# Expert layers of a four-layer Perceiver kernel: a ring of four weight buffer pairs, first four pairs loaded beside the stage in front, programs written out

## The chip, the cores and the metric

The kernel runs on one core of a Trainium2 chip. The metric is device microseconds (us) for one execution of the whole program. Engines are named as in the profile: PE is the matrix engine (PEld its weight loads), DVE the vector engine, ACT the activation engine, POOL the general one, SP the engine that here issues every DMA. "SPq" in a row is an instruction of SP's queue.

## The reference, cut to what matters

Twelve stages are added to a residual of 128 tokens by 256 values: in each of four layers a cross attention over 12544 context rows, an attention or recurrence over the 128 tokens, and a feed-forward part. Three of the feed-forward parts are layers of experts, each with 1024 hidden units, and all experts are computed for all tokens:

```python
# L0 feed-forward: a shared expert and 8 routed ones, weighted by the two largest router probabilities (gelu)
# L1 feed-forward: the token is masked to its one chosen expert, biases are added for all
for i in range(num_experts):
    mask = (indices == i).astype(x.dtype)[..., None]
    xi = x * mask
    h = jax.nn.relu(xi @ W1[i] + b1[i])
    out = out + (h @ W2[i] + b2[i])
# L3 feed-forward: two experts chosen by a hash of the first two values of the token
y = jnp.maximum(x_flat @ W1e + b1e, 0.0) @ W2e + b2e
return (acc + w[:, None] * y, None)
```

Each expert has W1 of 256 by 1024 and W2 of 1024 by 256 in float32, 1 MB (1024 KB) each, so 8 experts are 16 MB and the nine of L0 are 18 MB.

## The kernel before, in words

The stages run one after the other. Each is a `Stage` object that owns its memory and semaphores; its exit clears the semaphores and holds a barrier of all engines (line 68), and inside it a `Block` gives each engine its own program. All DMAs are issued by SP in program order on one queue.

The stages in question are `l0_ffn` (tiles `l0f_*`), `l1_ffn` (`l1f_*`) and `l3_ffn` (`l3f_*`), and the stages in front of them `l0_attn` (`l0a_*`, through `mamba`), `l1_attn` (`l1a_*`) and `l3_attn` (`l3a_*`). An expert stage normalizes the tokens, turns them (`xT`), loads small tensors (biases, router) and then works through its experts. Per expert, `hidden` is 16 matmuls of 128 by 128 into the banks `ph` (each recorded as two passes, so x32), ACT applies the activation into `hT`, and `output` is 8 matmuls of 128 by 256 into `py` (x16), which DVE adds into `acc` with the expert's weight (in `l1_ffn` the sum stays in `py`). PE does `hidden` of expert e+1 before `output` of expert e.

There are two buffers each of `w1` and `w2`, and the experts run in hardware loops over pairs, with register counters and addresses. SP's loop (here `l3_ffn`, lines 281 to 289) waits, in this order, until `hidden` has released a `w1` buffer and until `output` has released the `w2` buffer:

```python
after(sp, S.counted(f"h{b}"), i)
sp.dma_start(w1[b][:, :, :], ...).then_inc(S.counted(f"w1_{b}"), 16)
after(sp, S.counted(f"y{b}"), i)
sp.dma_start(w2[b][:, :, :], ...).then_inc(S.counted(f"w2_{b}"), 16)
```

The order of DMAs at the start differs: `l1_ffn` and `l3_ffn` issue the small tensors first and then weights; `l0_ffn` issues the shared expert's two weights first (lines 2964, 2965), then its six small tensors, then the rest. In all three PE waits for all small tensors (semaphore `small`) before it turns the biases, and this stands ahead of the first `hidden` in its program. In `l1_ffn` DVE copies each expert's masked tokens from `xe` to `xv` (line 3195), and PE reads `xv`.

## Time and profile before

| what | value |
|---|---|
| time, median of 3 runs | 2797.53 us (2797.25 to 2800.36) |
| the profiled execution's own time | 2803.17 us |
| its span in the trace | 2801.4 us, 59202 instructions |
| PE busy | 2371.6 us (85%), DVE 1827.4 us (65%), ACT 1249.7 us (45%) |
| mean granted clock of PE | 0.919 of full speed |
| DMA | 416.39 MB, mean 149 GB/s |
| first instruction of `l0_attn`, `l0_ffn`, and of the stage behind | 912.96, 967.68, 1053.09 us |
| the same of `l1_attn`, `l1_ffn`, and behind | 1511.20, 1546.34, 1629.22 us |
| the same of `l3_attn`, `l3_ffn`, and the store of the result | 2708.43, 2726.59, 2799.27 us |

Times inside the trace count from the span's start. A row of the timeline says when a group of like instructions began, how long it took, on which engine and line, what it wrote and read, and in brackets how long the engine had been idle before it and what ended that. PE's clock is granted at 1.00 or 0.50 of full speed (2.4 or 1.2 GHz); a value between them in a window is a mix of the two.

### The profile page before, as it was taken

How to read it: one execution, taken by the hardware profiler on the slowest of the kernel's cores; microseconds unless marked ns; L12 is line 12 of the kernel's file. 1: busy time of each engine (PE TensorE's matmuls, PEld its weight loads, DVE VectorE, ACT ScalarE, POOL GpSimd, SP SyncE). 2: the span in 40 equal slices, each digit the busy share in tenths (PEclk: the TensorE clock that was granted, in tenths of full speed). 3: DMA queues.
4: the chain of work that ended last, by engine and by line, in shares of the span. 5: the costliest groups of instructions: out<-in, count | busy, mean ns of one | idle time of the engine just before them, and what ended most of it. 6: DMA issues, size and time to landing. Idle time of an engine off the chain costs nothing. (4 is left out here: it accounts for less than half of the span.)

```text
span 2801.4 us, 59202 instructions
## 1 busy us (share of the span) xinstructions
PE 2371.6 (85%) x22114; PEld 1473.7 (53%) x22114; DVE 1827.4 (65%) x3030; ACT 1249.7 (45%) x2010; POOL 509.9 (18%) x290
## 2 busy tenths in 40 slices
PE   3489997999997394999997889999996449999978
PEld 3334433666664381666665645555555325555547
DVE  7666666888887516666662157777775757777721
ACT  2145554333332435777775233333330445555542
POOL 0045553000000002000000026555551010000000
PEclk7599999999998795999998899999997668999989
DMA  7467786556662266767660532222220146767526
GB/s 235 165 228 244 237 262 223 138 164 177 178 171 98 74 222 175 169 161 171 153 155 14 197 131 93 92 92 92 96 87 24 56 113 148 162 147 163 137 67 233
DMA packets 255636, 416.39 MB, mean 149 GB/s; under 512 B 32177, under 2 KB 216855, under 8 KB 255355
## 3 DMA queue, kind: packets, MB, share of 16 engines
q1 hardware_dynamic: 255482, 414.17, 51.4%
q8 instruction: 119, 1.95, 0.3%
q14 instruction: 35, 0.28, 0.0%
HBM read 323.26 MB, written 90.85 MB: 148 GB/s over the span
## 5 line engine op out<-in xcount | busy, mean ns | idle before, releaser
L1480 DVE CUSTOM_DVE_ANT_0 l1x_junk<-l1x_pm,l1x_mrow,l1x_top 128x896 bf16<-128x896 f32 x224 | 247.1, 1148 | 117.2 <-PE l1x_pm L1634 105.4
L1480 DVE CUSTOM_DVE_ANT_0 l3x_junk<-l3x_pm,l3x_mrow,l3x_top 128x896 bf16<-128x896 f32 x224 | 246.1, 1148 | 90.6 <-PE l3x_pm L1634 90.1
L1562 ACT ACTIVATE l1x_prob<-l1x_ring,l1x_mask_col 128x512 f32<-128x512 f32 x392 | 247.8, 684 | 115.7 <-PE l1x_ring L1654 114.6
L1565 ACT ACTIVATE l3x_prob<-l3x_ring 128x512 f32<-128x512 f32 x392 | 213.1, 595 | 163.1 <-PE l3x_ring L1658 163.1
L1050 ACT ACTIVATE l0x_att_pt<-l0x_att_pt 128x1024 f32<-128x1024 f32 x99 | 104.7, 1058 | 261.8 <-DVE l0x_att_pt L989 261.8
L2392 POOL TENSOR_TENSOR l2x_gk<-l2x_f,l2x_ks 128x1024 f32<-128x1024 f32 x98 | 182.4, 1897 | 157.4 <-DVEq L2239 157.4
L2286 ACT ACTIVATE l2x_fsq<-l2x_f 128x1024 f32<-128x1024 f32 x98 | 103.6, 1057 | 213.1 <-DVE l2x_f L2214 212.9
L1094 PE MATMUL l0x_att_pv<-l0x_wv,l0x_att_vin 128*128 128x512 f32 x392 | 194.4, 618 | 1.3 <-DVE l0x_att_tops L977 1.3
L2313 PE MATMUL l2x_kf<-l2w_w,l2x_nin 128*128 128x512 f32 x392 | 172.1, 599 | 3.9 <-DVE l2x_f L2214 3.4
L2214 DVE TENSOR_TENSOR l2x_f<-l2x_kf,l2w_bias 128x1024 f32<-128x1024 f32 x98 | 120.0, 1224 | 84.9 <-PE l2x_kf L2313 72.9
L2313 PE MATMUL l2x_kf<-l2w_w,l2w_first 128*128 128x512 f32 x392 | 171.2, 597 | 0.0
L1654 PE MATMUL l3x_ring<-l3x_q_rows,l3x_kt 99*128 99x128 bf16 x1568 | 155.3, 222 | 0.1
L1658 PE MATMUL l3x_ring<-l3x_ident,l3x_mtile 128*128 128x512 bf16 x392 | 151.3, 386 | 0.0
L1654 PEld LDWEIGHTS l3x_ring<-l3x_q_rows,l3x_kt 99*128 99x128 bf16 x1568 | 106.1, 98 | 66.5 <-issue 34.7
L2354 PE MATMUL l2x_M<-l2x_gk,l2x_f 128*64 128x130 f32 x1568 | 134.3, 275 | 4.5 <-PE l2x_kf L2313 4.5
L989 DVE TENSOR_TENSOR l0x_att_pt<-l0x_att_ps,l0x_att_tops 128x1024 f32<-128x1024 f32 x99 | 121.0, 1222 | 26.0 <-PE l0x_att_ps L1111 24.8
L2313 PEld LDWEIGHTS l2x_kf<-l2w_w,l2x_nin 128*128 128x128 f32 x392 | 74.4, 191 | 97.0 <-issue 92.4
L1654 PE MATMUL l1x_ring<-l1x_q_rows,l1x_kt 99*128 99x128 bf16 x1568 | 122.4, 221 | 2.9 <-ACT l1x_prob L1562 0.2
L1701 PE MATMUL l3x_O<-l3x_prob,l3x_v 128*17 128x128 f32 x3136 | 124.6, 277 | 0.2 <-ACT l3x_prob L1565 0.2
L1701 PE MATMUL l1x_O<-l1x_prob,l1x_v 128*17 128x128 f32 x3136 | 123.8, 275 | 1.0 <-ACT l1x_prob L1562 0.6
L1144 PEld LDWEIGHTS l0x_O<-l0x_att_pt,l0x_att_v 128*64 128x64 f32 x1568 | 83.6, 136 | 75.4 <-issue 72.8
L2313 PEld LDWEIGHTS l2x_kf<-l2w_w,l2w_first 128*128 128x128 f32 x392 | 74.6, 191 | 92.4 <-issue 92.0
(694 smaller groups left out, 4893.5 us busy)
## 6 DMA issues: line engine op xcount, KB each, us to landing
l1x_kt<-scratch_KS SPq DMA_DIRECT2D x84, 448.0 KB, 9.2
l3x_kt<-scratch_KS SPq DMA_DIRECT2D x84, 448.0 KB, 9.0
scratch_KT<-l0x_max_kf SPq DMA_DIRECT2D x28, 896.0 KB, 6.9
l0x_att_kt<-scratch_KT SPq DMA_DIRECT2D x56, 448.0 KB, 7.5
scratch_KS<-l0x_side_kp SPq DMA_DIRECT2D x14, 1344.0 KB, 13.8
scratch_KS<-l2x_side_kp SPq DMA_DIRECT2D x14, 1344.0 KB, 5.8
l0f_w<-L_ffn_exp_w SPq DMA_DIRECT2D x16, 1024.0 KB, 7.1
l1f_w<-L_ffn_W SPq DMA_DIRECT2D x16, 1024.0 KB, 6.3
```

The source lines that it names most:

```text
L989: dve.tensor_tensor(pt[u][:, :, :], psc[u][:, :, :].rearrange("p a (b q) -> p (a b) q", q=P), tops[:, :, :], ALU.subtract).then_inc(sem(f" ...
L1094: last = pe.matmul(pv[vb][:, 0:heads * vd], vin[b][:, d, s * P:(s + 1) * P], w_v[:, d, :], start=(d == 0), stop=(d == DC - 1))
L1480: dve.tensor_tensor_reduce(junk[x % 2][:, :, :], pm[x % 2][:, :, 0:SPLIT], mrow[b][:, :].rearrange("p (s k) -> p s k", s=2), 1.0, top[1 - ...
L1562: ins = act.activation(into, scores, ACT.Exp, bias=R.mask_col[:, bass.ds(m * TILES + n // 4, 1)])
L1565: ins = act.activation(into, scores, ACT.Exp)
L1654: last = pe.matmul(bank[:, k * P:(k + 1) * P], kt[b][:, h, t * P:(t + 1) * P], q_rows[b][:, h, :], start=(k == 0), stop=(keyed and k == 3) ...
L1658: last = pe.matmul(bank[:, :].rearrange("p (k q) -> p k q", q=P), self.mtile[b][:, t * P:(t + 1) * P], R.ident16[:, :].unsqueeze(1).broadc ...
L1701: last = pe.matmul(O[32 * k:32 * k + 17, n % 4 * P:(n % 4 + 1) * P], v[b][:, n // 4, 4 * (n % 4) + k, :], pt[n % 4][:, k, :], start=False, ...
L2214: dve.tensor_tensor(f[b][:, t, :], pf[u][:, :, :].rearrange("p a n -> p (a n)"), bias[:, :], ALU.add).then_inc(S.counted(f"f{u}"), 1)
L2313: last = pe.matmul(pf[u][:, n, :], nin[b][:, c, t * P:(t + 1) * P], w[:, c, n * BANK:(n + 1) * BANK], start=(c == 0), stop=(c == DC - 1))
L2354: last = pe.matmul(pM[64 * g:64 * g + 64, pair // 2, upper(pair)], f[b][:, t, h * HD:h * HD + HALF], gk[b][:, t, h, :], start=False, stop= ...
L2392: pool.tensor_tensor(gk[b][:, t, :, 0:HD], f[b][:, t, :].rearrange("p (h d) -> p h d", h=H), ks[b][:, 2, t, :].unsqueeze(2).broadcast_to([ ...
```

## The change

A class `ExpertWeights` holds four buffer pairs per expert layer. Its memory is taken in the stage in front (`l0_attn`, `l1_attn`, `l3_attn`), and there SP issues the eight DMAs of the first four experts without any wait, behind that stage's own loads (in `l1_attn`, whose loads were issued long before, SP had no program until now). In the expert stage SP issues the small tensors, then the remaining pairs, each when the expert four before it has released its buffers. The loops over pairs of all engines become straight programs over the experts, and POOL's start of the counters goes. In `l1_ffn` PE reads `xe` itself and the copies to `xv` go. The weights' own stage is closed behind the expert stage, which adds one more set of semaphore clears and one more barrier; the early memory of `l1_attn` is closed behind `l1_ffn` instead of behind `l1_attn`. The buffers of `FoldedKeys` are taken earlier.

The diff, cut to its core (the same edits recur in the three expert stages):

```diff
+class ExpertWeights:
+
+
+    def __init__(self, nc, name, pairs, depth=4):
+        self.S, self.pairs, self.depth = Stage(nc, name + "w"), pairs, depth
+        self.w1 = [self.S.sb(f"w1_{k}", [P, DC, 1024]) for k in range(depth)]
+        self.w2 = [self.S.sb(f"w2_{k}", [P, 8, DIM]) for k in range(depth)]
+
+    def load(self, sp, e):
+        S, k = self.S, e % self.depth
+        first, second = self.pairs[e]
+        if e >= self.depth:
+            sp.wait_ge(S.sem("h"), e - self.depth + 1)
+        sp.dma_start(self.w1[k][:, :, :], by_rows(first)).then_inc(S.sem(f"w1_{k}"), 16)
+        if e >= self.depth:
+            sp.wait_ge(S.sem("y"), e - self.depth + 1)
+        sp.dma_start(self.w2[k][:, :, :], by_rows(second)).then_inc(S.sem(f"w2_{k}"), 16)
...
+    def early(self, sp):
+        for e in range(self.depth):
+            self.load(sp, e)
+
+    def rest(self, sp):
+        for e in range(self.depth, len(self.pairs)):
+            self.load(sp, e)
+
+    def hidden(self, pe, e, bank, x):
+        S, k, last = self.S, e % self.depth, None
+        pe.wait_ge(S.sem(f"w1_{k}"), 16 * (e // self.depth + 1))
+        if e >= 2:
+            pe.wait_ge(S.sem("hT"), e - 1)
+        for f in range(8):
+            for c in range(DC):
+                last = pe.matmul(bank[:, f // 4, (f % 4) * P:(f % 4 + 1) * P], self.w1[k][:, c, f * P:(f + 1) * P],
+                                 x(c), start=(c == 0), stop=(c == DC - 1))
+        last.then_inc(S.sem("h"), 1)
...
+    def activate(self, act, e, hT, bank, kind, bias):
+        S, last = self.S, None
+        act.wait_ge(S.sem("h"), e + 1)
+        if e >= 2:
...
+        for f in range(8):
+            last = act.activation(hT[:, f, :], bank[:, f // 4, (f % 4) * P:(f % 4 + 1) * P], kind, bias=bias(f))
+        last.then_inc(S.sem("hT"), 1)
...
+    def output(self, pe, e, hT, out, whole=True):
+        S, k, last = self.S, e % self.depth, None
+        pe.wait_ge(S.sem(f"w2_{k}"), 16 * (e // self.depth + 1))
+        pe.wait_ge(S.sem("hT"), e + 1)
...
+        if whole and e >= 2:
+            pe.wait_ge(S.sem("added"), e - 1)
+        for f in range(8):
+            last = pe.matmul(out, hT[:, f, :], self.w2[k][:, f, :], start=(whole and f == 0), stop=(whole and f == 7),
+                             skip_group_check=not whole)
+        last.then_inc(S.sem("y"), 1)
...
+    R.experts = ExpertWeights(nc, "l3f", [(A["L3_ffn_W1"][e], A["L3_ffn_W2"][e]) for e in range(8)])
...
                 for n, name in enumerate(("bq", "bk", "bv")):
                     loads(sp.dma_start(bias[:, n * DIM:(n + 1) * DIM],
                                        A[f"L3_attn_{name}"].partition_broadcast(P)))
+                R.experts.early(sp)
...
             def _(sp):
                 loads(sp.dma_start(b1r[:, :], A["L3_ffn_b1"].rearrange("e (f p) -> (e f) p", p=P)))
                 loads(sp.dma_start(b2[:, :], A["L3_ffn_b2"]))
-                with sp.Fori(0, E // 2) as i:
-                    for b in range(2):
-                        e = 2 * i + b
-                        after(sp, S.counted(f"h{b}"), i)
-                        sp.dma_start(w1[b][:, :, :], A["L3_ffn_W1"][bass.ds(e, 1)].rearrange(
-                            "e (c p) n -> p (e c) n", p=P)).then_inc(S.counted(f"w1_{b}"), 16)
-                        after(sp, S.counted(f"y{b}"), i)
-                        sp.dma_start(w2[b][:, :, :], A["L3_ffn_W2"][bass.ds(e, 1)].rearrange(
-                            "e (c p) n -> p (e c) n", p=P)).then_inc(S.counted(f"w2_{b}"), 16)
+                X.rest(sp)
...
-                with dve.Fori(0, E // 2) as i:
-                    for b in range(2):
-                        after(dve, S.counted(f"y{b}"), i + 1)
-                        after(dve, S.counted(f"added{1 - b}"), i + b)
-                        dve.scalar_tensor_tensor(acc[:, :], py[b][:, 0:DIM], wt[:, bass.ds(i * 2 + b, 1)],
-                                                 acc[:, :], ALU.mult, ALU.add).then_inc(
-                            S.counted(f"added{b}"), 1)
-                after(dve, S.counted("added1"), E // 2)
+                for e in range(E):
+                    dve.wait_ge(X.S.sem("y"), e + 1)
+                    if e:
+                        dve.wait_ge(X.S.sem("added"), e)
+                    dve.scalar_tensor_tensor(acc[:, :], py[e % 2][:, 0:DIM], wt[:, e:e + 1], acc[:, :], ALU.mult,
+                                             ALU.add).then_inc(X.S.sem("added"), 1)
+                dve.wait_ge(X.S.sem("added"), E)
                 dve.tensor_copy(R.x[:, :], acc[:, :])
...
                 pe.wait_ge(S.sem("n_xT"), 1)
-                hidden(0, 0)
+                X.hidden(pe, 0, ph[0], lambda c: xT[:, c, :])
                 pe.wait_ge(S.sem("weights_of_experts"), 1)
                 pe.wait_ge(S.sem("b1_ready"), 1)
                 pe.transpose(pm[0:E, P:2 * P], wt[:, :], R.ident[:, :]).then_inc(S.sem("we_turned"), 1)
                 pe.wait_ge(S.sem("weT_ready"), 1)
                 pe.matmul(pm[:, DIM:2 * DIM], weT[:, :], b2[:, :], start=True, stop=True).then_inc(
                     S.sem("b2_mixed"), 1)
-                run_ahead(pe, E // 2, hidden, lambda ahead, now: (hidden(*ahead), output(*now)), output,
-                          started=True)
-
...
+                for e in range(1, E):
+                    X.hidden(pe, e, ph[e % 2], lambda c: xT[:, c, :])
+                    X.output(pe, e - 1, hT[(e - 1) % 2], py[(e - 1) % 2][:, 0:DIM])
+                X.output(pe, E - 1, hT[(E - 1) % 2], py[(E - 1) % 2][:, 0:DIM])
+    X.S.__exit__(None, None, None)
...
-def mamba(nc, A, R, name, weights, selective):
...
                 loads(sp.dma_start(w_out[:, :, :], by_rows(A[weights["out"]])))
+                if experts is not None:
+                    experts.early(sp)
...
+    R.experts = ExpertWeights(nc, "l0f", [(A["L0_ffn_shared_w1"], A["L0_ffn_shared_w2"])] + [
+        (A["L0_ffn_exp_w1"][e], A["L0_ffn_exp_w2"][e]) for e in range(8)])
...
-    with E.S as S:
+    S = E.S
+    with ExitStack() as banks:
...
+        R.experts = X = ExpertWeights(nc, "l1f", [(A["L1_ffn_W1"][e], A["L1_ffn_W2"][e]) for e in range(8)])
         loads = Loads(S.sem("loads"))
         with S.nc.Block() as block:
+            @block.sync
+            def _(sp):
+                X.early(sp)
...
-        w1 = [S.sb(f"w1_{b}", [P, DC, FF]) for b in range(2)]
-        w2 = [S.sb(f"w2_{b}", [P, FC, DIM]) for b in range(2)]
...
-                sp.dma_start(w1[0][:, :, :], by_rows(A["L0_ffn_shared_w1"])).then_inc(S.counted("w1_0"), 16)
-                sp.dma_start(w2[0][:, :, :], by_rows(A["L0_ffn_shared_w2"])).then_inc(S.counted("w2_0"), 16)
                 loads(sp.dma_start(b1r[0:E * FC, :], A["L0_ffn_exp_b1"].rearrange("e (f p) -> (e f) p", p=P)))
...
                 loads(sp.dma_start(br[:, :], A["L0_ffn_router_b"].partition_broadcast(P)))
-                with sp.Fori(0, E // 2) as i:
-                    for b in (1, 0):
-                        e = i * 2 + (1 - b)
-                        after(sp, S.counted(f"h{b}"), i + (1 - b))
...
-                        after(sp, S.counted(f"y{b}"), i + (1 - b))
...
+                X.rest(sp)
...
-                after(pe, S.counted("w1_0"), 16)
-                hidden(pe, 0)
...
+                X.hidden(pe, 0, ph[0], lambda c: xT[:, c, :])
                 pe.wait_ge(S.sem("weights_of_experts"), 1)
                 pe.wait_ge(S.sem("b1_ready"), 1)
                 pe.transpose(pm[0:E, P:2 * P], wt[:, :], R.ident[:, :]).then_inc(S.sem("we_turned"), 1)
                 pe.wait_ge(S.sem("weT_ready"), 1)
                 pe.matmul(pm[:, DIM:2 * DIM], weT[:, :], b2[:, :], start=True, stop=True).then_inc(
                     S.sem("b2_mixed"), 1)
...
-                with pe.Fori(0, E // 2) as i:
-                    for b in (1, 0):
-                        after(pe, S.counted(f"w1_{b}"), (i + (2 - b)) * 16)
-                        after(pe, S.counted(f"hT{b}"), i + (1 - b))
-                        hidden(pe, b)
-                        finish(i, 1 - b)
-                finish(E // 2, 0)
...
+                for e in range(1, E + 1):
+                    X.hidden(pe, e, ph[e % 2], lambda c: xT[:, c, :])
+                    X.output(pe, e - 1, hT[(e - 1) % 2], py[(e - 1) % 2][:, 0:DIM])
+                X.output(pe, E, hT[E % 2], py[E % 2][:, 0:DIM])
+
+    X.S.__exit__(None, None, None)
...
+        self.bias, self.bb = S.sb("bias", [P, self.W]), S.sb("bb", [P, DC, P])
+        self.first = S.sb("first", [P, DC, CHUNK])
...
-    def more_memory(self):
-        S = self.S
-        self.bias, self.bb = S.sb("bias", [P, self.W]), S.sb("bb", [P, DC, P])
-        self.first = S.sb("first", [P, DC, CHUNK])
...
                 loads(sp.dma_start(b2[:, :], A["L1_ffn_b2"]))
                 loads(sp.dma_start(wr[:, :, :], by_rows(A["L1_ffn_Wr"])))
                 loads(sp.dma_start(br[:, :], A["L1_ffn_br"].partition_broadcast(P)))
-                with sp.Fori(0, E // 2) as i:
-                    for b in range(2):
...
+                X.rest(sp)
                 F.load_first(sp, R.nT.rearrange("c p (n k) -> n p c k", k=CHUNK)[0])
...
                 dve.sem_inc(S.sem("xe"), 1)
-                with dve.Fori(0, E // 2) as i:
-                    for b in range(2):
-                        after(dve, S.counted(f"h{b}"), i)
-                        dve.tensor_copy(xv[b][:, :, :], xe[:, bass.ds(i * 2 + b, 1)].squeeze(1)).then_inc(
-                            S.counted(f"xv{b}"), 1)
-                dve.wait_ge(S.sem("y"), 1)
+                dve.wait_ge(X.S.sem("y"), E)
                 dve.tensor_tensor(R.x[:, :], R.x[:, :], py[:, 0:DIM], ALU.add)
...
-                def hidden(b, i):
-                    after(pe, S.counted(f"w1_{b}"), (i + 1) * 16)
-                    after(pe, S.counted(f"xv{b}"), i + 1)
-                    after(pe, S.counted(f"hT{b}"), i)
...
-                run_ahead(pe, E // 2, hidden, lambda ahead, now: (hidden(*ahead), output(*now)), output)
-                for b in range(2):
-                    after(pe, S.counted(f"used{b}"), E // 2)
-                pe.sem_inc(S.sem("y"), 1)
+                pe.wait_ge(S.sem("xe"), 1)
+                for e in range(E):
+                    X.hidden(pe, e, ph[e % 2], lambda c: xe[:, e, c, :])
+                    if e:
+                        X.output(pe, e - 1, hT[(e - 1) % 2], py[:, 0:DIM], whole=False)
+                X.output(pe, E - 1, hT[(E - 1) % 2], py[:, 0:DIM], whole=False)
 
             @block.gpsimd
             def _(pool):
-                start_counts(pool, S)
                 F.gpsimd(pool)
+    X.S.__exit__(None, None, None)
+    R.early.S.__exit__(None, None, None)
```

## Rows read from the trace of the kernel before

**Rows 1.** Chain that ended last, in order of time: start us, us, what.
```profile
2748.10 7.60 DMA l3f_w<-L_ffn_W
...
2755.74 3.84 PE l3f_ph L359 x32
...
2778.90 7.44 DMA l3f_w<-L_ffn_W
```

**Rows 2.** Timeline of `l3_ffn`: starts of `hidden` on PEld, and SP's loads.
```profile
2740.21 3.65 PEld L359 LDWEIGHTS l3f_ph<-l3f_xT,l3f_w 128*128 128x128 f32 x32 [0.33 <-DMA l3f_w<-L_ffn_W]
...
2747.13 3.76 PEld L359 LDWEIGHTS l3f_ph<-l3f_xT,l3f_w 128*128 128x128 f32 x32
...
2747.53 0.37 SPq L288 DMA_DIRECT2D l3f_w<-L_ffn_W  x1
...
2786.39 3.65 PEld L359 LDWEIGHTS l3f_ph<-l3f_xT,l3f_w 128*128 128x128 f32 x32 [1.38 <-DMA l3f_w<-L_ffn_W]
```

**Rows 3.** Timeline of `l0_attn` and `l0_ffn`: a held issue, the start, and `hidden`.
```profile
915.64 2.21 SPq L2588 DMA_DIRECT2D l0a_w_out<-L_attn_W_out  x1
...
970.98 0.46 SPq L2971 DMA_DIRECT2D l0f_br<-L_ffn_router_b  x1
...
978.93 0.18 PEld L3041 LDWEIGHTS l0f_pm<-ident,l0f_b1r 72*128 72x128 f32 x1 [8.77 <-DMA l0f_br<-L_ffn_router_b]
...
987.06 3.65 PEld L2944 LDWEIGHTS l0f_ph<-l0f_xT,l0f_w 128*128 128x128 f32 x32 [0.33 <-issue]
...
1040.20 3.65 PEld L2944 LDWEIGHTS l0f_ph<-l0f_xT,l0f_w 128*128 128x128 f32 x32 [0.17 <-DMA l0f_w<-L_ffn_exp_w]
```

**Rows 4.** Timeline of `l1_ffn`: small loads, `xe`, `xv`, and `hidden`.
```profile
1547.89 0.47 SPq L3158 DMA_DIRECT2D l1f_br<-L_ffn_br  x1
...
1550.77 0.18 PEld L3220 LDWEIGHTS l1f_pb<-ident,l1f_b1r 64*128 64x128 f32 x1 [2.08 <-DMA l1f_br<-L_ffn_br]
...
1559.76 2.47 DVE L3188 TENSOR_TENSOR l1f_xe<-l1f_xT,l1f_pb 128x1024 f32<-128x1024 f32 x2 [4.10 <-PE l1f_pb L3230]
1562.68 1.37 DVE L3195 COPY l1f_xv<-l1f_xe 128x256 f32 x2 [0.45 <-DVE l1f_xe L3188]
1564.09 10.15 PEld L3242 LDWEIGHTS l1f_ph<-l1f_xv,l1f_w 128*128 128x128 f32 x64 [4.15 <-issue]
...
1577.51 3.76 PEld L3242 LDWEIGHTS l1f_ph<-l1f_xv,l1f_w 128*128 128x128 f32 x32
...
1616.80 3.65 PEld L3242 LDWEIGHTS l1f_ph<-l1f_xv,l1f_w 128*128 128x128 f32 x32 [1.24 <-DMA l1f_w<-L_ffn_W]
```

**Rows 5.** Timeline of `l3_attn` and the start of `l3_ffn`.
```profile
2710.88 0.43 SPq L207 DMA_DIRECT2D l3a_bias<-L_attn_bv  x1
...
2715.48 0.50 PEld L247 LDWEIGHTS l3a_pqk<-l3a_w,l3a_xT 128*128 128x128 f32 x2 [4.56 <-DMA l3a_bias<-L_attn_bv]
...
2725.11 0.42 DVE L233 TENSOR_TENSOR tokens<-tokens,l3a_qk 128x256 f32<-128x256 f32 x1
...
2726.64 0.43 DVE L124 BATCH_NORM_STATS2 l3f_nw<-tokens 128x6 f32<-128x256 f32 x1 [1.11 <-PEq L68]
...
2729.41 0.18 PEld L351 LDWEIGHTS l3f_pm<-ident,l3f_b1r 64*128 64x128 f32 x1 [0.33 <-issue]
...
2733.14 5.77 PEld L359 LDWEIGHTS l3f_ph<-l3f_xT,l3f_w 128*128 128x128 f32 x32 [3.55 <-issue]
```

**Rows 6.** Windows of time: stretch, its length, busy of PE, PEld, DVE, ACT, POOL, then PE's clock, DMA share, GB/s.
```profile
2713.00:2715.00 2.00, 0.00 (x0) 0.00 (x0) 0.00 (x0) 0.00 (x0) 0.00 (x0) 0.50 0.44 111
2730.00:2740.00 10.00, 6.46 (x35) 6.08 (x35) 3.66 (x20) 0.66 (x3) 0.00 (x0) 0.62 1.05 384
...
1562.50:1564.00 1.50, 0.00 (x0) 0.00 (x0) 1.32 (x2) 0.00 (x0) 1.22 (x1) 0.81 0.00 0
1564.00:1570.20 6.20, 6.08 (x28) 6.11 (x29) 0.06 (x1) 0.00 (x0) 0.00 (x0) 0.50 0.00 0
```

**Rows 7.** The page's queue of instruction loads: packets, MB, share of 16 engines.
```profile
q8 instruction: 119, 1.95, 0.3%
```

More of the change, by code:

```diff
@@ L336, in _ @@
                 act.wait_ge(S.sem("b1_ready"), 1)
-                with act.Fori(0, E // 2) as i:
-                    for b in range(2):
-                        act.wait_ge(S.sem("b1_ready"), 1)
-                        after(act, S.counted(f"h{b}"), i + 1)
-                        after(act, S.counted(f"y{b}"), i)
-                        for f in range(FC):
-                            last = act.activation(hT[b][:, f, :], ph[b][:, f // 4, (f % 4) * P:(f % 4 + 1) * P],
-                                                  ACT.Relu, bias=b1[:, bass.ds(i * 2 + b, 1), f])
-                        last.then_inc(S.counted(f"hT{b}"), 1)
+                for e in range(E):
+                    X.activate(act, e, hT[e % 2], ph[e % 2], ACT.Relu, lambda f: b1[:, e, f:f + 1])
             @block.tensor
@@ L2923, in l0_ffn @@
     FC = FF // P
+    X = R.experts
     with Stage(nc, "l0f") as S:
-        w1 = [S.sb(f"w1_{b}", [P, DC, FF]) for b in range(2)]
-        w2 = [S.sb(f"w2_{b}", [P, FC, DIM]) for b in range(2)]
         b1, b1r = S.sb("b1", [P, E + 1, FC]), S.sb("b1r", [(E + 1) * FC, P])
@@ L2939, in l0_ffn @@
         loads = Loads(S.sem("small"))
-        def hidden(pe, b):
-            for f in range(FC):
-                for c in range(DC):
-                    last = pe.matmul(ph[b][:, f // 4, (f % 4) * P:(f % 4 + 1) * P], w1[b][:, c, f * P:(f + 1) * P],
-                                     xT[:, c, :], start=(c == 0), stop=(c == DC - 1))
-            last.then_inc(S.counted(f"h{b}"), 1)
-        def output(pe, b):
-            for f in range(FC):
-                last = pe.matmul(py[b][:, 0:DIM], hT[b][:, f, :], w2[b][:, f, :], start=(f == 0), stop=(f == FC - 1))
-            last.then_inc(S.counted(f"y{b}"), 1)
-        def gelu(act, b, bias):
-            for f in range(FC):
-                last = act.activation(hT[b][:, f, :], ph[b][:, f // 4, (f % 4) * P:(f % 4 + 1) * P], ACT.Gelu,
-                                      bias=bias(f))
-            last.then_inc(S.counted(f"hT{b}"), 1)
         with S.nc.Block() as block:
@@ L3205, in _ @@
                 act.wait_ge(S.sem("b1_ready"), 1)
-                with act.Fori(0, E // 2) as i:
-                    for b in range(2):
-                        act.wait_ge(S.sem("b1_ready"), 1)
-                        after(act, S.counted(f"h{b}"), i + 1)
-                        after(act, S.counted(f"used{b}"), i)
-                        for f in range(FC):
-                            last = act.activation(hT[b][:, f, :], ph[b][:, f // 4, (f % 4) * P:(f % 4 + 1) * P],
-                                                  ACT.Relu, bias=b1[:, bass.ds(i * 2 + b, 1), f])
-                        last.then_inc(S.counted(f"hT{b}"), 1)
+                for e in range(E):
+                    X.activate(act, e, hT[e % 2], ph[e % 2], ACT.Relu, lambda f: b1[:, e, f:f + 1])
             @block.tensor
```

101 lines of the change are left out of this document (21 added, 80 removed).

## The prediction, made before the changed kernel was run

> **What bounds the kernel now.** I read the page first for the busy engines: PE leads over the whole span, but that is a mean over twelve stages, and the change touches three expert stages and the three in front of them. So I followed the chain of waits back from the end of the program, which lies in the last expert stage. It is made of two things in turn: PE's `hidden` and `output`, and in every second expert a weight transfer that ended last. [rows 1] show it: the DMA that was issued at 2748.10 took 7.60 us, and `hidden` started 0.04 us after it; 2778.90 plus 7.44 us is the same again. These stages are bound by PE, with a wait for a transfer in every pair.
>
> Next I read the timeline of the expert stages for why that transfer is late. In [rows 2] SP issues the next `w2` only at 2747.53, when `output` has released the buffer, and the `w1` that the chain waits for stands behind it in SP's order. With two buffers a load can be issued no earlier than one expert ahead, and it lands 7.3 to 7.6 us later, which is longer than PE needs for an expert. An undisturbed expert takes 2747.13 - 2740.21 = 6.92 us from `hidden` to `hidden` [rows 2].
>
> Then I read how each stage starts, since the loads are moved there. `l0_ffn`: PE stands idle 8.77 us until the last small tensor, whose load was issued at 970.98 behind the shared expert's 2 MB, has landed at 978.93 [rows 3]. `l1_ffn`: the same kind of load, with no weights ahead of it, landed 1550.77 - 1547.89 = 2.88 us after its issue; PE later waits for `xv` [rows 4]. `l3_ffn`: the small tensors were there at 2729.41, and PE waited another 3.55 us for `w1` [rows 5].
>
> **The change part by part.** *The ring.* Between the first and the last `hidden` of these rows, at 6.92 us an expert, what is over is the wait for transfers. `l3_ffn`: 2786.39 - 2740.21 = 46.18 us for 6 experts, less 41.52, leaves 4.66 us [rows 2]. `l0_ffn`: 1040.20 - 987.06 = 53.14 us for 7, less 48.44, leaves 4.70 us [rows 3]. `l1_ffn`: 1616.80 - 1577.51 = 39.29 us for 5, less 34.60, leaves 4.69 us [rows 4]. With four pairs resident at the start and each later pair asked for four experts ahead, 27 us, a load of 7.6 us is hidden; the whole rest (8 MB, 10 MB in `l0_ffn`) needs 22 to 27 us at the 384 GB/s of a full stretch [rows 6], and PE needs about 28 us for the first four experts and as much again for the others. So the ring takes 14.05 us. Bounds: nothing, if the gaps came back in another form, and 14.05.
>
> *The straight programs.* The gaps of [rows 1] end with the transfer, to 0.04 us, so the loops' own cost on PE lies inside them and is counted above. I take nothing more.
>
> *The start of `l0_ffn`.* Its two shared weights leave the front of the queue, so the six small loads are issued some 0.9 us earlier, and nothing lies ahead of them: the early loads begin at about 918 us, when SP comes out of the 2.21 us that the issue of `w_out` took [rows 3], 8.39 MB at 384 GB/s [rows 6] are 22 us, and `l0_ffn` starts only at 967.68. The last small load is then issued at about 970.05 and lands, like that of `l1_ffn`, 2.9 us later, at 973.0; the broadcast of 128 KB ahead of it may make it 974.7, by the 4.60 us from 2710.88 to 2715.48 that such a broadcast took in `l3_attn` [rows 5]. Against 978.93 that is 4.2 to 6.0 us; I take 5.7, nearer to the like loads of `l1_ffn`. Router, softmax and the first `hidden` hang on that point and move with it.
>
> *The start of `l1_ffn`.* The early loads have the whole of `l1_attn`, 35 us, with nothing else on the queue. Small loads come first as before. PE waits for `xe`, whole at 1562.23, and starts at about 1562.5 in place of 1564.09: 1.6 us [rows 4]. The clock fell from 1.00 to 0.50 about 0.9 us after that point (0.81 is the mean from 1562.5 to 1564.0), and stayed low to 1570.2 [rows 6], which makes the first two `hidden` 10.15 us in place of twice 3.65 [rows 4]. Should an earlier start keep the clock up, 2.85 us more are saved; no row decides that, so it is a bound and not in the sum.
>
> *The start of `l3_ffn`.* Here the moved loads cost. `l3_attn` is short: its own last load is issued at 2710.88 and it ends near 2725.5 [rows 5]. The eight early loads follow it; while that stage's loads end, the queue is 0.44 busy from 2713 to 2715 [rows 6], which leaves room for about 2 x 0.56 x 384 = 0.43 MB; the other 7.96 MB need 20.7 us, to 2735.7. The small tensors of `l3_ffn` are issued at about 2727 behind them, and land at about 2736.5. PE waits for those before its first `hidden`, which so starts at about 2736.9 in place of 2733.14: 3.8 us lost. What was queued behind that wait on PE, the bias transposes and the first `hidden`, is late with it; DVE's routing ends before, so it is no second delay. That small loads wait for what stands ahead of them on the queue is what `l0_ffn` shows, 978.93 - 970.98 = 7.95 us against 2.88 us [rows 3, 4]. If they passed the weights instead, they would land near 2729.4 as before, `hidden` would start at about 2730, and the term would be a gain of 3.0 us and the sum -22.9. The Trainium skill (DMA: Bandwidth & Descriptors, section on queues, rings and completion order) has each DMA engine take the descriptors of a queue in ring order: a rule that speaks against the early loads in this stage. By it the sum is the one with the loss, and the row on `l0_ffn` agrees with it. Bounds: a gain of 3.0 and a loss of 6.0. SP can also be held while it issues (2.21 us in [rows 3]); if it is still issuing at 2725.5 the stage in front ends late by 1 to 3 us, but that is covered by the same wait to 2736.5.
>
> *The extra close.* Each expert stage gets one more set of clears and one more barrier; the early memory of `l1_attn` is closed elsewhere, at no net cost. A whole change of stage, with a block's end, clears and barrier, is 1.11 us of DVE's idle time [rows 5]; I take less than half, 0.5 us, and 1.5 for three. Bounds: 0 and 3.3.
>
> *The stages in front.* Eight more DMA issues on SP, 0.4 to 0.5 us each, cost nothing in `l0_attn` and `l1_attn`, where SP has nothing left to do; the cover is the length of these stages. In `l3_attn` the cover is thin, as said.
>
> **Sum.** -14.05 (ring) - 5.7 (start of `l0_ffn`) - 1.6 (`l1_ffn`) + 3.8 (`l3_ffn`) + 1.5 (closes) = -16.05 us. The profiled execution took 2803.17 us, 1.8 us more than its span and 5.6 more than the median; the terms are stretches of a few stages and hold for the median too: 2797.53 - 16.05 = 2781.5 us, 0.57% less.
>
> **The rivals.** *The clock stays up in `l1_ffn`,* or the pauses fall better elsewhere: 2.85 us less, 2778.6. For it: the clock was still full at 1562.5; against: a pause is left there. It changes the size, not the sign.
>
> *The transfers were hidden anyway,* that is, the ring removes little since PE is bound another way, for instance by ACT or by `output`. [rows 1] speak against it: only a DMA stands between the PE pieces. It would leave -2.0 us with the start terms, 2795.5, no change.
>
> *The loads of instructions become a wait.* Loops repeat instructions that are at hand; written out, PE's 768 to 864 matmul and weight-load instructions of each stage must be brought in, and now beside the weights' transfers. The page has 119 such packets of 1.95 MB, 16 KB each [rows 7]. Some ten more on PE would be read; a stall of 1.6 us each takes the gain to nothing, and 2.2 us each makes the kernel 0.2% slower. If such a packet waits as long as the small load of `l0_ffn` did, 7.95 us, of which half is hidden by work in hand, ten cost 40 us: 2821. Against it: queue q8 uses 0.3% of the engines, and no PE gap in these stages is left without a DMA, ACT or DVE that explains it. The Trainium skill (Runtime: NRT & Kernel Launch, section on instruction fetch mechanics) holds that straight code is brought in ahead of need and that it is branches that stall; by that rule this rival falls away, but no row here shows the straight form of these programs.
>
> *The early loads do not land early*, a change that does not do what it says: only `l3_ffn` can show this, and there with at most 6 us, so 2783.7.
>
> **How the numbers follow.** The forecast with its own size, 0.58; the clock rival, 0.22; early loads that cost 6 us in `l3_ffn`, 0.07; hidden anyway, 0.08; instruction loads, 0.05. The range goes from 2774 (clock, no loss at `l3_ffn`, cheap closes) to 2790 (the weaker start of `l0_ffn`, 6 us in `l3_ffn`, dear closes, and a first `hidden` or two more at the low clock). 0.2% is 5.6 us, about what a measurement of this kernel can tell from no change. The first three cases are faster, 0.87; no change 0.09, which takes in part of the instruction case; slower 0.04.
>
> **What would show it.** In the changed trace: no DMA wait ahead of `hidden` after the first expert, and 6.9 us from one to the next; PE's idle time ahead of the bias transposes of `l0_ffn` near 3 us in place of 8.77; the first `hidden` of `l3_ffn` some 10 us behind the stage's start, behind a wait for `l3f_b`; DVE's idle time at the end of each expert stage longer by about 0.5 us. I am wrong if gaps inside `hidden` or `output` appear with no releaser but issue, or if one of the stages in front grows by more than 1 us.

## The result, and the profile after

The changed kernel took 2785.04 us (median of 5 runs, 2783.66 to 2786.1), the kernel before 2797.25 us beside it: ratio 0.9952, 95% interval 0.9941 to 0.9964, that is 12.2 us less where 16.05 were forecast. A second comparison on another chip gave 0.9955 (0.9943 to 0.9966). The time lies in the range. The parts don't all lie where they were forecast.

The chain that ended last, in `l3_ffn` of the changed kernel (start us, us, what):

```profile
2707.77 3.05 SPq L338
2710.82 0.05 issue
2710.87 7.43 DMA l3f_b<-L_ffn_b
2718.30 0.04 issue
2718.34 0.36 PE l3f_pm L394
...
2733.75 3.57 PE l3f_ph L222 x32
2737.32 3.46 PE l3f_py L242 x16
2740.78 3.57 PE l3f_ph L222 x32
```

The weight transfers of [rows 1] are gone from the chain; from there on PE follows PE. In their place stands one wait at the stage's start: SP took 3.05 us to issue the first small tensor, and the second landed 7.43 us after its issue.

The timeline of `l0_ffn` (start us, us, engine, line, what it wrote and read, idle time ahead of it and what ended that):

```profile
970.74 0.46 SPq L2982 DMA_DIRECT2D l0f_br<-L_ffn_router_b  x1
973.95 0.18 PEld L3035 LDWEIGHTS l0f_pm<-ident,l0f_b1r 72*128 72x128 f32 x1 [3.10 <-DMA l0f_br<-L_ffn_router_b]
...
982.50 3.65 PEld L222 LDWEIGHTS l0f_ph<-l0f_xT,l0fw_w 128*128 128x128 f32 x32 [0.33 <-issue]
...
989.42 3.76 PEld L222 LDWEIGHTS l0f_ph<-l0f_xT,l0fw_w 128*128 128x128 f32 x32
...
1031.58 3.76 PEld L222 LDWEIGHTS l0f_ph<-l0f_xT,l0fw_w 128*128 128x128 f32 x32
...
1044.83 0.43 DVE L124 BATCH_NORM_STATS2 l1x_nw<-tokens 128x6 f32<-128x256 f32 x1 [1.54 <-PEq L68]
```

Against [rows 3] the wait for the last small tensor fell from 8.77 to 3.10 us. From the first to the last `hidden` shown it is now 49.08 us for seven experts, 7.01 each, and no row between them names a DMA. The close of the stage left DVE idle 1.54 us (1.22 before).

The same of `l1_ffn`:

```profile
1552.15 7.22 PEld L222 LDWEIGHTS l1f_ph<-l1f_xe,l1fw_w 128*128 128x128 f32 x64 [2.42 <-issue]
1559.29 3.33 PEld L242 LDWEIGHTS l1f_py<-l1fw_w,l1f_hT 128*128 128x128 f32 x16
1562.64 3.76 PEld L222 LDWEIGHTS l1f_ph<-l1f_xe,l1fw_w 128*128 128x128 f32 x32
...
1597.78 3.76 PEld L222 LDWEIGHTS l1f_ph<-l1f_xe,l1fw_w 128*128 128x128 f32 x32
...
1611.64 0.17 DVE L2224 MEMSET l2x_zl<- 128x128 f32 x1 [2.54 <-PEq L68]
```

The pause ahead of the first `hidden` is 2.42 us in place of 4.15 [rows 4], the first two take 7.22 us in place of 10.15, and five experts take 35.14 us, 7.03 each.

And of `l3_attn` and the start of `l3_ffn`:

```profile
2690.39 0.43 SPq L202 DMA_DIRECT2D l3fw_w<-L_ffn_W  x1
2690.87 0.47 SPq L205 DMA_DIRECT2D l3fw_w<-L_ffn_W  x1
2691.38 2.90 SPq L202 DMA_DIRECT2D l3fw_w<-L_ffn_W  x1
...
2695.96 0.50 PEld L307 LDWEIGHTS l3a_pqk<-l3a_w,l3a_xT 128*128 128x128 f32 x2 [6.01 <-DMA l3a_bias<-L_attn_bv]
...
2705.43 1.37 SPq L205 DMA_DIRECT2D l3fw_w<-L_ffn_W  x1
...
2707.81 0.43 DVE L124 BATCH_NORM_STATS2 l3f_nw<-tokens 128x6 f32<-128x256 f32 x1 [1.91 <-PEq L68]
...
2718.34 0.18 PEld L394 LDWEIGHTS l3f_pm<-ident,l3f_b1r 64*128 64x128 f32 x1 [8.09 <-DMA l3f_b<-L_ffn_b]
2718.63 6.53 PEld L222 LDWEIGHTS l3f_ph<-l3f_xT,l3fw_w 128*128 128x128 f32 x32
```

Two things against [rows 5]. `l3_attn` itself waits longer for its last bias (6.01 us of idle time for 4.56), and it closes later (1.91 us for 1.11): SP was issuing early loads until 2706.80, 0.9 us behind DVE's last instruction there. And `l3_ffn`'s first `hidden` starts 31.2 us behind `l3_attn`'s start, where before it was 24.7.

How full the queue was, in windows (stretch, its length, busy of PE, PEld, DVE, ACT, POOL, PE's clock, DMA share, GB/s):

```profile
2691.00:2696.00 5.00, 0.04 (x1) 0.04 (x1) 0.00 (x0) 0.00 (x0) 0.00 (x0) 0.50 0.85 207
2696.00:2706.00 10.00, 5.20 (x8) 2.49 (x8) 3.93 (x12) 0.22 (x1) 0.00 (x0) 0.67 1.06 377
2706.00:2710.00 4.00, 0.03 (x1) 0.04 (x1) 1.34 (x5) 1.49 (x2) 0.00 (x0) 0.50 1.05 382
```

Only after `l3_attn`'s own loads had ended did the early loads run at the rate of [rows 6]; in the 5 us before, beside the bias broadcasts, it was 207 GB/s.

### The profile page after: what moved, and what is told of

It reads as the page before. It is cut to its first block and busy times, and to the rows that moved or that the text cites. A ratio compares the mean times of both kernels' runs of the same rounds, so it can differ in the third digit from the quotient of the medians.

```text
span 2783.7 us, 58694 instructions
## 1 busy us (share of the span) xinstructions
PE 2362.9 (85%) x22112; PEld 1470.0 (53%) x22114; DVE 1824.1 (66%) x3022; ACT 1250.0 (45%) x2010; POOL 509.9 (18%) x290
## 5 line engine op out<-in xcount | busy, mean ns | idle before, releaser
L2235 DVE TENSOR_TENSOR l2x_f<-l2x_kf,l2w_bias 128x1024 f32<-128x1024 f32 x98 | 120.0, 1224 | 86.5 <-PE l2x_kf L2334 74.5
L2334 PEld LDWEIGHTS l2x_kf<-l2w_w,l2x_nin 128*128 128x128 f32 x392 | 74.4, 191 | 97.0 <-issue 92.4
```

Of the source, the lines that this page charges most:

```text
L2235: dve.tensor_tensor(f[b][:, t, :], pf[u][:, :, :].rearrange("p a n -> p (a n)"), bias[:, :], ALU.add).then_inc(S.counted(f"f{u}"), 1)
L2334: last = pe.matmul(pf[u][:, n, :], nin[b][:, c, t * P:(t + 1) * P], w[:, c, n * BANK:(n + 1) * BANK], start=(c == 0), stop=(c == DC - 1))
```

## The experiments

All are edits of the changed kernel. Ratios are to the kernel before, timed beside them: 2798.84 us for e1 to e4, 2795.54 us for e5 to e8, 2798.36 us for e9 to e12. The unchanged stages differ by a few us from one execution to the next (e9, below), so stages are compared as well as times. A stage is counted from its first rows on DVE to those of the next stage, the last one to the start of DVE's last copy.

**e1: the straight programs without the ring.**

```diff
-    def __init__(self, nc, name, pairs, depth=4):
+    def __init__(self, nc, name, pairs, depth=2):
...
-                R.experts.early(sp)
...
                 loads(sp.dma_start(b2[:, :], A["L3_ffn_b2"]))
+                X.early(sp)
                 X.rest(sp)
```

The same is done to the early loads of `l0_ffn` and `l1_ffn`; in `l0_ffn` the shared pair comes ahead of the small tensors, as before.

> Two buffer pairs as before and no load in a stage in front; only the straight programs, the start of l1_ffn without the copies to xv, and the extra closes are left of the change. Theory (the ring takes the transfer waits): with two pairs the waits for a transfer of 1.3 to 1.6 us stay in each pair of experts, and the time is that of before, 2797 us, less at most 4 us in l1_ffn (1.3 for the start, 2.9 for the clock) and with 0.3 to 1 us for the closes: 2794 to 2798. Rival (the loops on PE and SP made the gaps): the gaps go with the loops, and the time is near 2785.

2801.18 us, ratio 1.0007 (0.9999 to 1.0016), above the 2794 to 2798 us that were expected. PEld in its `l3_ffn`:

```profile
2753.51 3.65 PEld L222 LDWEIGHTS l3f_ph<-l3f_xT,l3fw_w 128*128 128x128 f32 x32 [1.44 <-DMA l3fw_w<-L_ffn_W]
...
2768.88 3.65 PEld L222 LDWEIGHTS l3f_ph<-l3f_xT,l3fw_w 128*128 128x128 f32 x32 [1.37 <-DMA l3fw_w<-L_ffn_W]
...
2785.35 3.65 PEld L222 LDWEIGHTS l3f_ph<-l3f_xT,l3fw_w 128*128 128x128 f32 x32 [2.53 <-DMA l3fw_w<-L_ffn_W]
```

The waits of [rows 2] are all there without a loop. The loops did not make them, and writing the programs out brings no time as a whole.

**e2: the ring, with all loads in the expert stage.** Depth 4, otherwise the edit of e1.

> Four pairs and straight programs as in the changed kernel, but every load is issued in the expert stage itself, in the order of before: small tensors ahead of the weights in l1_ffn and l3_ffn, behind the shared pair in l0_ffn. Theory (the ring brings 12.3 us; the early loads bring 5.2 us in l0_ffn, nothing in l1 and cost 9.3 us in l3): 2785.0 + 5.2 - 9.3 = 2781 us. Rival (the early loads are worth having, and part of the ring's gain needs them because the first experts would wait for their weights): over 2787 us, with DMA waits ahead of hidden in the first three experts.

2784.39 us, ratio 0.995 (0.9937 to 0.9962), the same as the whole change. From the second expert on no `hidden` waits for a transfer; in `l0_ffn` it is 7.03 us each. One wait is left: the first `hidden` of `l3_ffn` still waits for its own `w1`, 3.18 us of PEld's time (3.55 before [rows 5]), as the chain that ended last shows:

```profile
2711.72 4.96 DMA l3fw_w<-L_ffn_W
2716.68 0.14 issue
2716.82 6.47 PE l3f_ph L222 x32
```

The three expert stages are 5.1, 4.9 and 4.9 us shorter than in e1, which differs by the depth alone: that is what the ring is worth. The forecast of 2781 was 3.4 us too low, as e3 shows why: the loss in l3 is 6.5 us here and not 9.3.

**e3: `l3_ffn`'s loads back in `l3_ffn`.** The first hunk of e1 for `l3_attn` alone.

> The changed kernel, but l3_ffn's four pairs are loaded in l3_ffn itself, behind its two small tensors; l0 and l1 keep their early loads. Theory (the early loads hold up l3_attn's bias, SP and l3_ffn's small tensors): hidden(0) of l3_ffn starts some 7.2 us earlier, l3_attn ends 2.1 us earlier, hidden(1) to hidden(7) keep their 42.1 us: 2785.0 - 9.3 = 2775.7 us, 2774 to 2778. Rival (the loss at the start of l3_ffn has another cause, and the early loads hide w1's transfer): no gain, or 3.5 us more, 2785 to 2788.5.

2779.17 us, ratio 0.9924 (0.9911 to 0.9936). From `l3_attn`'s start to DVE's last copy it is 85.9 us, against 92.4 in the changed kernel: 6.5 us back, of which the first `hidden` has 6.0 (25.1 against 31.1 us behind the start). `l3_attn` itself takes 18.9 us against 20.3. That is less than the 9.3 us expected, and the time lies above the 2774 to 2778 us given: `l3_attn` gave back 1.4 of 2.1 us, and the start of `l3_ffn` 4.6 of 7.2, since the first `hidden` now waits for its `w1` as in e2. In e2 and e3 `l0_ffn` differs by its early loads alone: 81.7 and 76.5 us; `l1_ffn`, likewise, 77.26 and 77.18. So early loading, in the order of the changed kernel, is worth 5.2 us in l0, nothing in l1, and costs 6.5 us in l3. In l0 it takes the shared pair from in front of the six small tensors; whether the same pair issued behind them in `l0_ffn` itself would bring as much was not tried.

**e4: `l3_ffn`'s small tensors ahead of the early loads.**

```diff
+                X.small(sp.dma_start(X.b1r[:, :], A["L3_ffn_b1"].rearrange("e (f p) -> (e f) p", p=P)))
+                X.small(sp.dma_start(X.b2[:, :], A["L3_ffn_b2"]))
                 X.early(sp)
```

This is SP's program of `l3_attn`; `l3_ffn` no longer loads the two.

> The changed kernel, but l3_ffn's two small tensors b1r and b2 are loaded in l3_attn, after its own loads and ahead of the eight early loads. Theory (the small tensors stand behind 8 MB on the queue): PE's wait of 8.09 us ahead of the bias transposes goes, hidden(0) starts about 7 us earlier, while l3_attn's 2.1 us of loss stay, with up to 1 us more as SP issues two more loads: 2778 to 2779 us. Rival (PE is limited by the transfers themselves, whose 8 MB end only near 2716): hidden(0) or hidden(1) then waits for w1 instead, and the time stays at 2783 to 2786.

2779.24 us, ratio 0.9923 (0.991 to 0.9936). The start of `l3_ffn` in it:

```profile
2709.25 0.43 DVE L124 BATCH_NORM_STATS2 l3f_nw<-tokens 128x6 f32<-128x256 f32 x1 [2.60 <-PEq L68]
...
2712.02 0.18 PEld L395 LDWEIGHTS l3f_pm<-ident,l3fw_b1r 64*128 64x128 f32 x1 [0.33 <-issue]
2712.68 6.23 PEld L222 LDWEIGHTS l3f_ph<-l3f_xT,l3fw_w 128*128 128x128 f32 x32 [0.48 <-DVE l3f_xT L149]
```

The wait of 8.09 us is gone with all the early loads still there, so 40 KB had held PE up, not the weights. The edit also issues the two tensors one stage earlier; in e3, where `l3_ffn` issues them with no weights ahead of them, PE doesn't wait for them either (0.33 us ahead of the bias transposes). `hidden` follows 3.43 us behind the stage's start, against 6.25 in e3: once the small tensors come first, weights that are already there are worth 2.8 us. `l3_attn` is longer still, 21.2 us: its bias comes late (6.75 us of idle time ahead of its first projection) and its close is held for 2.60 us by SP's issues. Of the forecast 6 to 7 us, 6.7 came.

**e6: two early pairs, and behind `l3_attn`'s own loads.** As e4, and:

```diff
+                sp.wait_ge(S.sem("weights"), loads.total)
-                X.early(sp)
+                X.early(sp, 2)
```

> As e4_l3_small_first, but SP waits until l3_attn's own loads have landed, then issues only two of the four early pairs; the other two follow in l3_ffn. Theory (the early loads share the DMA engines with l3_attn's bias broadcasts and hold SP at the stage's end): l3_attn falls from 21.3 us to the 18.1 of before, SP's issues take 0.4 to 0.6 us each, hidden(0) of l3_ffn starts 3.4 us behind the stage's start as in e4, and the time is 3.2 us under e4: 2776 us. Rival (two pairs are too few at the start): a wait for w1 ahead of hidden(2) of 2 us or more, and the time at e4's 2779. Rival (l3_attn is longer for another cause): it stays over 20 us.

2774.24 us, ratio 0.9923 (0.991 to 0.9936). SP's early issues and `l3_ffn`'s start:

```profile
2699.37 0.38 SPq L202 DMA_DIRECT2D l3fw_w<-L_ffn_W  x1
2699.80 0.47 SPq L205 DMA_DIRECT2D l3fw_w<-L_ffn_W  x1
2700.31 0.58 SPq L202 DMA_DIRECT2D l3fw_w<-L_ffn_W  x1
2700.93 0.93 SPq L205 DMA_DIRECT2D l3fw_w<-L_ffn_W  x1
...
2714.12 5.85 PEld L223 LDWEIGHTS l3f_ph<-l3f_xT,l3fw_w 128*128 128x128 f32 x32 [0.48 <-DVE l3f_xT L149]
```

`l3_attn` fell from 21.2 to 18.8 us, no issue was held, and no later `hidden` waited. `l3_attn` and `l3_ffn` together, to DVE's last copy, take 82.8 us against 85.7 in e4, the 3.2 expected less 0.3. Against e3, which loads nothing early for `l3_ffn`, it is 3.1 us less. The time does not show it: the ratio is that of e4. The profile is that of the slowest of five runs (2780.34 us) and has `l1_xattn` and the end of `l2_xattn`, which no edit touches, 2.5 and 1.6 us longer than in e4; that says nothing of the median, so the gain rests on the stages alone. The edit changes two things, how many pairs come early and what they wait for, and no run tells them apart.

**e5: the closes behind one barrier.**

```diff
+        close_with(S, X.S)
-    X.S.__exit__(None, None, None)
+    X.S.memory.__exit__(None, None, None)
```

`close_with` has the semaphores of `X.S` cleared together with those of `S`.

> The changed kernel, but the semaphores of the ring (and in l1_ffn those of the early memory) are cleared together with those of the expert stage, behind one barrier; nothing else differs. Theory (the extra barriers cost what DVE's idle time at the stage ends grew by, 0.32 us in l0_ffn, 1.26 in l1_ffn and at most 0.5 in l3_ffn): DVE's gap at those ends falls back to about 1.2 us, and the time is 1.6 to 2.0 us less, 2783. Rival (the clears themselves cost it, not the barriers): the gaps stay at 1.5 and 2.5 us, and the time at 2785.

2785.83 us, ratio 0.9967 (0.9954 to 0.998): no gain that the time can show, and its profile has 2.3 us more in `l2_attn` alone. The gaps give the price: DVE's idle time behind `l0_ffn` fell from 1.54 to 1.22 us, behind `l1_ffn` from 2.54 to 2.01, and from the last copy to the store of the result from 1.39 to 1.18. The barriers taken out are one in `l0_ffn`, two in `l1_ffn` (one of them moved there from `l1_attn`) and one in `l3_ffn`; they had cost 0.32 + 0.53 + 0.21 = 1.06 us. In `l1_ffn` the gap did not fall to the 1.2 us expected: 0.7 us stay that are not the barriers.

**e7: the copies to `xv` again.**

```diff
+                for e in range(E):
+                    if e >= 2:
+                        dve.wait_ge(X.S.sem("h"), e - 1)
+                    dve.tensor_copy(xv[e % 2][:, :, :], xe[:, e, :, :]).then_inc(S.sem("xv"), 1)
```

> The changed kernel, but in l1_ffn DVE copies each expert's tokens to xv again, two ahead, as before the change. Theory (the start of l1_ffn without the copies gave 1.3 us, and the shorter pause ahead of it kept the clock up): the pause ahead of the first hidden grows from 2.42 to about 4.1 us, the first two hidden take 10.15 us in place of 7.22, and the time is 4 us more, 2789. Rival (where the clock falls hangs on when the stage begins, not on this pause: with the same pause of 2.42 us the first two hidden took 7.22 us in two runs and 8.85 in three): 1.5 us more for the pause and the first two hidden anywhere from 7.2 to 10.2 us, 2786.5 to 2789.

2787.76 us, ratio 0.997 (0.9958 to 0.9982). Neither theory had the pause right:

```profile
1550.74 0.49 DVE L3162 COPY l1f_xv<-l1f_xe 128x256 f32<-128x256 f32 x2
```

Two copies take 0.49 us here and 1.37 in the loop [rows 4], and the pause grows from 2.42 only to 2.80. So the copy cost 0.38 us; the other 1.35 us of the pause of 4.15 came with the loops. Nearly all of it is the first copy of DVE's loop: it began 0.31 us later behind `xe` and took 1.18 us where it takes 0.29 here, in all three profiles of the kernel before. The seven copies behind it, with addresses from the loop's register, took 0.27 to 0.30 us, as the copies do here. The first two `hidden` took 8.85 us, as they did in e1, e2, e3, e5 and e6, which have no copies. So `l1_ffn` is 1.9 us longer than in the changed kernel, 1.6 of it by the clock. More lies elsewhere: the end of `l2_xattn` is 1.9 us longer, and `l3_attn`, with the code of the changed kernel, 1.3 us. For the time the run is inconclusive.

**e8 and e11: all small tensors in the stage in front.** e5 and e6 together, and the six small tensors of `l0_ffn` and the four of `l1_ffn` are loaded in `l0_attn` and `l1_attn` ahead of the early weights, as in e4.

> e5 and e6 together, and also the small tensors of l0_ffn and l1_ffn are loaded in l0_attn and l1_attn, ahead of the early weights. Theory: 2785.0 less 9.0 (l3, as e6), less 1.8 (closes), less about 3.0 in l0_ffn, whose PE waits for its small tensors until 5.6 us behind the stage's start, while xT is there at about 2.6 us, and less 1.4 in l1_ffn: 2770 us. Rival (DVE's norm and routing set the start of the expert stages, so earlier tensors change nothing in l0 and l1): 2774 us.

2771.76 us, ratio 0.9917 (0.9904 to 0.993).

```profile
971.54 0.29 PEld L149 LDWEIGHTS l0f_pt<-ident,l0f_xn 128*128 128x128 f32 x2 [4.27 <-DVE l0f_xn L135]
971.81 0.23 PEld L3053 LDWEIGHTS l0f_pm<-ident,l0fw_b1r 72*128 72x128 f32 x1
972.82 0.93 PEld L3057 LDWEIGHTS l0f_pt<-l0fw_wr,l0f_xT 128*128 128x128 f32 x4 [0.78 <-DVE l0f_xT L155]
973.63 5.85 PEld L229 LDWEIGHTS l0f_ph<-l0f_xT,l0fw_w 128*128 128x128 f32 x32
```

PE no longer waits for any load in `l0_ffn`: what is left ahead of the router is DVE's turn of the tokens. `l0_ffn` takes 73.4 us (76.4 in the changed kernel), `l1_ffn` 74.5 (75.7), and `l3_attn` and `l3_ffn` 81.7 (92.4): 14.9 us by the stages. The time shows less, so it was run again beside the changed kernel:

> e8_all_small_first once more, on the same chip as the changed kernel, to compare the two directly. By the stages of e8's profile (l0_ffn 73.4 us against 76.4, l1_ffn some 1.2 less, l3_attn 18.1 against 20.3, l3_ffn 63.6 against 72.1 to DVE's last copy) it is 15 us under the changed kernel: ratio of the two 0.9946, and 0.990 of before. The rival, that unchanged stages take part of it back, would give e8's first ratio again, 0.9917 of before.

2774.94 us, ratio 0.9912 (0.9898 to 0.9925), and 9.8 us, 0.35%, under the changed kernel's 2784.74 beside it. The rival held: the touched stages repeat (73.4, 74.4 and 82.4 us), and unchanged ones give part back. Windows over `l2_xattn`'s end, `l2_attn` and `l3_xattn`, first of the changed kernel (e10), then of e11, from stage start to stage start:

```profile
2094.60:2155.70 61.10, 35.29 (x341) 28.96 (x341) 32.69 (x83) 2.80 (x10) 11.13 (x6) 0.77 0.06 21
2155.70:2233.00 77.30, 33.88 (x186) 31.22 (x186) 52.80 (x63) 28.37 (x77) 0.00 (x0) 0.68 0.16 51
2260.10:2687.30 427.20, 387.83 (x5669) 218.34 (x5669) 296.72 (x591) 256.08 (x439) 29.94 (x27) 0.95 0.64 144
```

```profile
2089.80:2152.60 62.80, 36.99 (x341) 29.70 (x341) 32.67 (x83) 2.81 (x10) 11.09 (x6) 0.76 0.07 20
2152.60:2231.90 79.30, 31.97 (x186) 29.30 (x186) 52.82 (x64) 28.40 (x77) 0.00 (x0) 0.72 0.16 49
2259.20:2687.40 428.20, 388.44 (x5669) 218.59 (x5669) 297.94 (x591) 256.18 (x439) 30.19 (x27) 0.95 0.64 144
```

The same instructions take 1.7, 2.0 and 1.0 us more. In the first of the three PE's busy time grew by just that, 1.70 us, at a granted clock of 0.76 for 0.77. In `l2_attn` PE was busy 1.9 us less and the stage still longer. Its last 32 matmuls, for which the end of the stage waits, show why (first e10, then e11):

```profile
2223.74 3.84 PE L2741 MATMUL l2a_py<-l2a_state,ident 128*128 128x128 f32 x32 [0.35 <-DVEq L2680]
```

```profile
2221.06 5.47 PE L2758 MATMUL l2a_py<-l2a_state,ident 128*128 128x128 f32 x32 [3.12 <-DVEq L2697]
```

They took 1.63 us more, at a granted clock of 0.70 in place of 1.00, behind a pause of 3.12 us in place of 0.35. In e5 they took the same 5.47 us. The three runs whose closes are joined (e5, e8 and e11) have an `l2_attn` of 77.8 to 79.3 us, the eight other profiles of the changed program and its edits 77.0 to 77.3. So this part is perhaps no chance but comes with that edit; no run isolates it.

**e9, e10 and e12: the same programs profiled again.**

> The kernel before, profiled once more, for the stages that the change doesn't touch. If where the clock falls differs from execution to execution, l2_xattn's tail (64.2 us before, 61.0 to 62.9 in the runs of the changed programs), l3_xattn (429.4 against 427.1 to 429.9) and the first two hidden of l1_ffn (10.15 us before, 8.85 or 7.22 in all others) come out otherwise than in the first profile, with nothing changed. If the change caused these differences, 64.2, 429.4 and 10.15 us come again.

> The changed kernel once more, beside the next one. Ratio 0.995 to 0.996 of before as in its first timing; l3_attn over 19.5 us and hidden(0) of l3_ffn at 31 us behind l3_attn's start, as in the first profile; the first two hidden of l1_ffn at 7.22 or 8.85 us, by where the clock falls.

> The kernel before, a third profile, for the same question as e9: which of 64.2, 429.4 and 10.15 us come again.

The kernel before took 2798.81 and 2795.58 us in these single runs, the changed one 2784.74 (median of 6). The first two `hidden` of `l1_ffn` in e9 and in e12:

```profile
1565.77 8.55 PEld L3242 LDWEIGHTS l1f_ph<-l1f_xv,l1f_w 128*128 128x128 f32 x64 [4.15 <-issue]
```

```profile
1562.18 8.72 PEld L3242 LDWEIGHTS l1f_ph<-l1f_xv,l1f_w 128*128 128x128 f32 x64 [4.15 <-issue]
```

The same program, the same pause of 4.15 us, and 8.55, 8.72 and 10.15 us, at a granted clock of 0.83, 0.82 and 0.70: where the clock falls is not fixed by the program. `l2_xattn`'s end took 62.5 and 62.9 us (64.2 in the first profile), `l3_xattn` 427.2 and 427.4 (429.4), `l3_attn` 16.8 and 16.9 (18.2). So the first profile of before was long in just these places, and a difference of 2 us in one profile of an unchanged stage says nothing. The changed kernel repeated itself in every touched stage (76.5, 75.7, 20.2 us, `hidden` 31.0 us behind `l3_attn`'s start, and 7.22 us for the two `hidden`).

## Why the prediction was right, and where it was not

By stages, with the middle one of three profiles of before and the mean of two of after: `l0_ffn` 85.4 to 76.45, `l1_attn` 35.0 to 34.1, `l1_ffn` 81.7 to 75.7, `l3_attn` with `l3_ffn` to DVE's last copy 87.6 to 92.35. That is -8.95 - 0.9 - 6.0 + 4.75 = -11.1 us of the 12.2 measured.

*The ring* was right in its mechanism: depth alone gives 4.9 to 5.1 us a stage (e1 against e2). Its size was forecast as 14.05 us and is 4.06 + 4.15 + 4.13 = 12.3 us by the same rows. The mis-sized term is the pace of 6.92 us an expert. The row that it came from was a `hidden` behind a pause, which takes 3.65 us; one that follows `output` without a pause takes 3.76, and the pace is 7.01 to 7.03. Over 18 experts that is the 1.7 us.

*The straight programs* at nothing: right as a whole (e1). In one place it was not: the start of the loop on DVE made up most of 1.35 us of the pause in `l1_ffn` (e7), which the prediction had put down to the copies.

*The start of `l0_ffn`*, forecast at 5.7 us, is 5.66: from 12.17 to 6.51 us behind the stage's start. The first `hidden` then ran longer (6.34 us at a granted clock of 0.56, for 5.24 at 0.68), and the second came 7.63 us behind it in place of 7.21, so that 5.2 stay, as e2 against e3 shows too.

*The start of `l1_ffn`*, forecast at 1.6 us, is 1.26 against the first profile of before, and 1.3 to 1.7 against the other two. The clock rival came true as well in the changed kernel: the first two `hidden` ran at the full clock (1.00 granted) and took 7.22 us, in both of its profiles and in e4; in the eight other profiles of edits of it they took 8.85 (0.81 in e3 and e7). So that part hangs on where the clock falls. Of the 2.93 us against the first profile of before, 1.3 to 1.5 are left against the other two. The Trainium skill (TensorE: Matmul & The Clock Gate, Part 1) has the chip's watch on PE's activity run on its own and not start with the kernel, so that the point of the change moves from run to run. The three times of one program agree with it.

*The start of `l3_ffn`* is the step that failed in size. The loss was forecast at 3.8 us with a bound of 6.0. It is 6.45 against the first profile of before, and 7.8 against the others (31.0 against 23.2 us). The mechanism is the one forecast, that the small tensors wait behind the early loads: in e4 they come first and the wait is gone, with all the early loads still there. The Trainium skill (DMA: Bandwidth & Descriptors, section on queues, rings and completion order) lets each DMA engine take a queue's descriptors in ring order. The 7.43 us of a tensor of 8 KB behind the weights, and no wait ahead of them in e4, agree with it. What was wrong is the working of the time to empty the queue: it was taken at 384 GB/s once `l3_attn`'s loads are over, and had the small tensors land 28.1 us behind that stage's start. The second landed at 30.8. While the bias broadcasts were under way the queue moved 207 GB/s for 5 us, which against 384 is an estimated 2.3 us.

The price of the issues was wrong too. They were put at 0.4 to 0.5 us each; the eight took 16.4 us of SP's time in `l3_attn`, and some 14 to 15 us in `l0_attn` and `l1_attn`, where nothing waited for SP. That a held SP ends `l3_attn` late was foreseen, and that the same wait covers it. What was not is that its bias comes later, by 1.4 us against [rows 5]. The stage was 2.1 us longer than in the first profile of before, 3.4 than in the other two, and 1.4 than in e3, which differs by these early loads alone. So one of the prediction's own signs of being wrong, a stage in front that grows by more than 1 us, came true. In the changed kernel this lies under the wait for the small tensors; where that wait is gone (e4) it is 2.5 us that can be had back (e6).

*The extra closes* at 1.5 us are 1.06 (e5). The early memory of `l1_attn` is closed in another place: DVE's idle time at the end of that stage fell from 1.27 to 0.35 us, and that at the end of `l1_ffn` is 2.01 us with one barrier, 1.28 before, so the 0.9 us there stand against 0.7 here.

*The rivals.* Transfers hidden anyway: no, e1. Instruction loads as a wait: no. The page of the changed kernel has five packets more than [rows 7]:

```profile
q8 instruction: 124, 2.03, 0.3%
```

No gap inside `hidden` or `output` is left without a releaser, and e1 is the same in time. The rule that straight code is brought in ahead of need (Runtime: NRT & Kernel Launch, instruction fetch mechanics, in the Trainium skill) agrees with both. Early loads that cost 6 us in l3: yes, and 0.5 to 1.8 us more, which the clock in `l1_ffn` paid for.

So the forecast was too good by 1.7 us at the ring and by 2.7 to 4 at the start of `l3_ffn`, and 1.3 to 2.9 us from the clock and 0.4 from the closes went the other way. The clock was not in the sum, so its part is luck; the range held partly because these cancel.
